# Global attention with heads on 64 rows of the array, and a sum over keys for four heads at a time

## The edit

`kz` becomes `kst`, with two heads to a tile and no zeros. Each score matmul reads 64 partitions: the even head rows 0 to 63, the odd head rows 64 to 127. An A event is two heads in two adjacent banks (0,1 or 4,5: a ring of two pairs), with one maximum over both. An S event is one head in one bank of a ring of three (2, 6, 7), with one exponential of up to 512 columns. A V event sums four heads instead of two, and there is one V for four S. The causal mask is added by two 64-row matmuls a head instead of one 128-row matmul. In the preparation the keys' eviction is one copy instead of two, and the memsets of `kz` are gone.

```diff
-        RING, BC = (0, 1, 2), 3
-        psB = [4, 6]
+        RING, SRING, BC = (0, 4), (2, 6, 7), 3
...
-        V_LAG, M_LAG, C_LAG = 2, 10, 5
+        V_LAG, M_LAG, C_LAG = 4, 10, 9
...
-                nc.gpsimd.memset(kz[:, :, g * G * P:(g + 1) * G * P].bitcast(f32), 0.0).then_inc(s_kz_zero, 1)
...
-                    if n > 3:
-                        act.wait_ge(s_b_pv, n - 3)
-                    sc.activation(pb[:, n % 4, :, 0:w], banks[:, psB[n % 2]:psB[n % 2] + 2, 0:w], ACT.Exp).then_inc(s_b_exp, 1)
+                    if n > 7:
+                        act.wait_ge(s_b_pv, (n - 8) // 4 + 1)
+                    sc.activation(pb[:, n % 8, 0:w], psum[SRING[n % 3]][:, 0:w], ACT.Exp).then_inc(s_b_exp, 1)
...
-                    ve.tensor_copy(kzv[0:64, 0], src[0:64])
-                    ve.tensor_copy(kzv[64:128, 1], src[64:128]).then_inc(s_m_kz, 1)
+                    ve.tensor_copy(kst[:, :, k * P:(k + 1) * P], src).then_inc(s_m_kst, 1)
...
-                    ve.tensor_reduce(mpart[:, 4 * CH[ch][0] + h, k, c:c + 1], ring_bank[ev, n][:, 0:w], AX.X, ALU.max).then_inc(s_a_max, 1)
+                    hd, b = 4 * CH[ch][0] + 2 * hp, ring_bank[ev, n]
+                    ve.tensor_reduce(mpart[:, hd:hd + 2, k, c], banks[:, b:b + 2, 0:w], AX.X, ALU.max).then_inc(s_a_max, 1)
...
-                    ins = te.matmul(bank[:, 0:w], qst[:, hd // 2, k * P:(k + 1) * P], kz[:, hd, 512 * c:512 * c + w],
-                                    start=True, stop=not diag, skip_group_check=True)
+                    for h in range(2):
+                        r = head_rows(h)
+                        last = te.matmul(psum[b + h][:, 0:w], qst[r, pair, k * P:(k + 1) * P], kst[r, pair, 512 * c:512 * c + w],
+                                         start=True, stop=not diag, skip_group_check=True)
                     if diag:
-                        ins = te.matmul(bank[:, w - P:w], identb[:], cmask[:, 0, :], start=False, stop=True, skip_group_check=True)
+                        for a in range(2):
+                            for h in range(2):
+                                r = head_rows(h)
+                                last = te.matmul(psum[b + h][:, w - P:w], half_id[r, a, :], cmask[r, 0, a, :], start=False, stop=a == 1, skip_group_check=True)
...
-                    if n > 1:
-                        pe.wait_ge(s_b_exp, n - 1)
-                    for h2 in range(2):
...
+                    if n > 2:
+                        pe.wait_ge(s_b_exp, n - 2)
+                    diag = j >= 4 * q
+                    r, pair, score = head_rows(h), 2 * g + h // 2, psum[SRING[n % 3]]
+                    last = te.matmul(score[:, 0:512 - lo], kst[r, pair, j * P:(j + 1) * P], qst[r, pair, 512 * q + lo:512 * (q + 1)],
+                                     start=True, stop=not diag, skip_group_check=True)
...
-                    for h in (2 * hp, 2 * hp + 1):
+                    for h in range(4):
                         last = te.matmul(psum[BC][32 * h:32 * h + VW, lo:512], vv[:, j, 4 * g + h, :],
-                                         pb[:, n % 4, h % 2, 0:512 - lo],
+                                         pb[:, 4 * (n % 2) + h, 0:512 - lo],
                                          start=j == 0, stop=j == 4 * q + 3, skip_group_check=True)
```

More of the change, by code:

```diff
@@ L129, in macaron_kernel @@
         s_m_qst = sem("m_qst")
-        s_m_kz = sem("m_kz")
+        s_m_kst = sem("m_kst")
         s_a_max = sem("a_max")
@@ L139, in macaron_kernel @@
         s_dve_link = sem("dve_link")
-        s_kz_zero = sem("kz_zero")
         s_m_KT = sem("m_KT")
@@ L169, in macaron_kernel @@
         shift = sb("shift", [P, 2, P])
-        masks = sb("masks", [P, 5, P], bf16)
-        wmask, cmask = masks[:, 0:3], masks[:, 3:5]
+        masks = sb("masks", [P, 9, P], bf16)
+        wmask, half_id = masks[:, 0:3], masks[:, 3:5]
+        cmask = masks[:, 5:9].rearrange("p (a s) k -> p a s k", a=2)
         nhalf = sb("nhalf", [P, 32])
@@ L181, in macaron_kernel @@
         psum = [banks[:, i, :] for i in range(8)]
-        RING, BC = (0, 1, 2), 3
-        psB = [4, 6]
-        ARENA = 38384
+        RING, SRING, BC = (0, 4), (2, 6, 7), 3
+        ARENA = 38128
         arena = sb("arena", [P, ARENA])
@@ L232, in macaron_kernel @@
         ffn_words = at[0]
+        mask_in = gl.rearrange("p a b -> p (a b)")[:, 0:9 * P].rearrange("p (n c) -> p n c", n=9)
         spare = xa[1][:, 1:, :].rearrange("p t d -> p (t d)")
@@ L238, in macaron_kernel @@
         bdm = spare[:, 14 * P:15 * P]
-        mask_in = spare[:, 9 * P:14 * P].rearrange("p (n c) -> p n c", n=5)
         yT = spare[:, 0:2 * G * P].rearrange("p (n c) -> p n c", n=2)
@@ L242, in macaron_kernel @@
         at[0] = 0
-        kz = view([P, MH, NTOK], bf16)
+        SW = MH * HD
+        msq = view([P, G, 2 * SW])
+        nb = view([P, 2, G, SW])
+        kst = view([P, MH // 2, NTOK], bf16)
         qst = view([P, MH // 2, NTOK], bf16)
@@ L246, in macaron_kernel @@
         shared = at[0]
-        SW = MH * HD
         wqk = view([P, 2, SW])
-        msq = view([P, G, 2 * SW])
         mqkg = view([P, G, 3 * SW])
@@ L255, in macaron_kernel @@
         mnt = view([P, G * 2 * MH])
-        nb = view([P, 2, G, SW])
         stk = view([P, 2, G, MH, 8, HD], bf16)
@@ L262, in macaron_kernel @@
         mr1 = view([P, 2, G, 2])
-        pb = view([P, 4, 2, 512])
+        pb = view([P, 8, 512])
         cT = view([P, 512])
@@ L288, in macaron_kernel @@
             for k in range(4 * q, 4 * q + 4):
-                for h in range(4):
-                    for c in range(q + 1):
+                for c in range(q + 1):
+                    for hp in range(2):
                         a_list.append(("A", len(a_units)))
-                        a_units.append((n, k, h, c))
+                        a_units.append((n, k, hp, c))
             a_list.append(("P", n))
@@ L306, in macaron_kernel @@
         a_due = {m: a_events.index(("P", m)) + 1 for m in range(len(CH))}
-        s_start = {m: sum(8 * (q + 1) for g, q in CH[:m]) for m in range(len(CH))}
-        MARGIN = 8
+        s_start = {m: sum(16 * (q + 1) for g, q in CH[:m]) for m in range(len(CH))}
+        MARGIN = 16
         credit = 0
@@ L318, in macaron_kernel @@
             for j in range(4 * q + 4):
-                for hp in range(2):
+                for h in range(4):
                     emit(("S", len(s_units)))
-                    s_units.append((n, j, hp))
+                    s_units.append((n, j, h))
                     done, now = len(a_events) - len(a_list), len(s_units)
@@ L328, in macaron_kernel @@
                         emit(a_list.pop(0))
-                    while v_next < len(s_units) - (0 if (n, j, hp) == (len(CH) - 1, 4 * q + 3, 1) else V_LAG):
+                    while 4 * v_next + 4 <= len(s_units) - (0 if (n, j, h) == (len(CH) - 1, 4 * q + 3, 3) else V_LAG):
                         emit(("V", v_next))
-                        ch, jj, hh = s_units[v_next]
-                        if (jj, hh) == (4 * CH[ch][1] + 3, 1):
+                        ch, jj, _ = s_units[4 * v_next]
+                        if jj == 4 * CH[ch][1] + 3:
                             v_last[ch] = v_next
@@ L344, in macaron_kernel @@
         ring = [e for e in sched if e[0] in "AMC"]
-        ring_bank = {e: psum[RING[i % len(RING)]] for i, e in enumerate(ring)}
+        ring_bank = {e: RING[i % len(RING)] for i, e in enumerate(ring)}
         ring_before = {e: ring[i - len(RING)] if i >= len(RING) else ("", 0) for i, e in enumerate(ring)}
@@ L730, in _ @@
                     act.wait_ge(s_m_mT, n + 1)
-                    src = ring_bank[ev, n].bitcast(bf16).rearrange("p (t c q) -> p c t q", t=G, c=2)
+                    src = psum[ring_bank[ev, n]].bitcast(bf16).rearrange("p (t c q) -> p c t q", t=G, c=2)
                     for r in (8 * MS, 64 + 8 * MS):
@@ L736, in _ @@
                 elif ev == "S":
-                    ch, j, hp = s_units[n]
+                    ch, j, h = s_units[n]
                     w = 512 - max(0, P * (j - 4 * CH[ch][1]))
                     act.wait_ge(s_b_score, n + 1)
-                    if n > 3:
-                        act.wait_ge(s_b_pv, n - 3)
-                    sc.activation(pb[:, n % 4, :, 0:w], banks[:, psB[n % 2]:psB[n % 2] + 2, 0:w], ACT.Exp).then_inc(s_b_exp, 1)
+                    if n > 7:
+                        act.wait_ge(s_b_pv, (n - 8) // 4 + 1)
+                    sc.activation(pb[:, n % 8, 0:w], psum[SRING[n % 3]][:, 0:w], ACT.Exp).then_inc(s_b_exp, 1)
                 elif ev == "E":
@@ L1036, in k_stack_ev @@
             def k_stack_ev(g):
-                dve.wait_ge(s_kz_zero, g + 1)
                 for t in range(G):
@@ L1041, in k_stack_ev @@
                     src = psum[2 + t % 2].bitcast(bf16).rearrange("p (c t) -> p c t", c=MH // 2)
-                    kzv = kz[:, :, k * P:(k + 1) * P].rearrange("p (c a) t -> p a c t", a=2)
```

(53 more changed lines are left out.)

## What the kernel has to compute

```python
def _L0_attn_ref(x, W_DQ, W_UQ, W_DKV, W_UKV, W_QR, W_KR, W_O, q_norm_w, k_norm_w):
    H, HD = 16, 8
    scale = HD ** (-0.5)
    xh = x.reshape(b, t, H, HD).transpose(0, 2, 1, 3)
    ...
    q = jnp.concatenate([q_c_norm, q_r], axis=-1)
    ...
    k = jnp.concatenate([k_c_norm, k_r], axis=-1)
    scores = jnp.einsum('bhqd,bhkd->bhqk', q, k) * scale
    causal = jnp.triu(jnp.full((t, t), -jnp.inf, dtype=scores.dtype), k=1)
    attn = jax.nn.softmax(scores + causal, axis=-1)
    ctx = jnp.einsum('bhqk,bhkd->bhqd', attn, v_c)
    out = jnp.einsum('bhtd,od->bhto', ctx, W_O)
```

## Baseline

| what | before |
|---|---|
| time, median of 3 (range) | 1550.93 us (1550.87 to 1551.33) |
| span of the profiled execution | 1548.8 us |
| PE busy | 1395.5 us (90%) |
| DVE busy | 1222.2 us (79%) |
| ACT busy | 1004.6 us (65%) |
| mean granted TensorE clock | 0.968 |
| PE's share of the chain of waits | 54% |
| of it lines 1423, 1382 and 1407 | 17%, 9%, 8% |

### One profiled run, no edit

The page is one execution under the profiler, slowest core; times in us unless marked ns, Lnnn a source line. Parts: engine busy times, 40 slices in busy tenths (PEclk is TensorE's granted clock), DMA queues, the critical chain, the costliest instruction groups (busy, mean ns, idle before and its releaser), DMA issues.

```text
span 1548.8 us, 26573 instructions
## 1 busy us (share of the span) xinstructions
PE 1395.5 (90%) x9466; PEld 762.8 (49%) x9466; DVE 1222.2 (79%) x2406; ACT 1004.6 (65%) x2375; POOL 546.5 (35%) x417
## 2 busy tenths in 40 slices
PE   4999899999954789999999999999969999999988
PEld 2777656777623423322333322222336766676665
DVE  7999878999769778776567776655379998799985
ACT  2889839998336334555555555555649997499982
POOL 5777537776245000000000000000057775467761
PEclk9999999999978799999999999999979999999999
DMA  6000000000000000000000100000000000000000
GB/s 198 2 1 2 2 1 1 2 1 1 1 4 1 1 1 1 1 0 1 1 1 0 55 1 0 1 0 1 1 1 2 1 1 1 1 2 1 1 2 28
DMA packets 11721, 12.64 MB, mean 8 GB/s; under 512 B 2941, under 2 KB 10791, under 8 KB 11335
## 3 DMA queue, kind: packets, MB, share of 16 engines
q1 hardware_dynamic: 11527, 10.82, 2.1%
q0 software_dynamic: 64, 0.13, 0.1%
HBM read 9.90 MB, written 1.05 MB: 7 GB/s over the span
## 4 chain that ended last, share of the span: by engine, by line
PE 54%; DVE 24%; issue 10%; ACT 2%; POOL 1%; DVEq 0%; POOLq 0%; ACTq 0%
PE banks L1423 17%; PE banks L1382 9%; PE banks L1407 8%; PE banks L1128 7%; DVE arena L809 5%; DVE arena L815 4%; PE banks L1252 2%; PE banks L1255 2%; PE banks L1124 2%; DVE arena L857 2%; DVE arena L796 2%; PE banks L1264 2%; DVE arena L800 2%; DVE arena L1061 1%; PE banks L1410 1%
## 5 line engine op out<-in xcount | busy, mean ns | idle before, releaser
L1061 DVE TENSOR_REDUCE arena<-banks 128x1 f32<-128x512 f32 (+3 forms) x640 | 369.6, 608 | 178.4 <-PE banks L1382 105.5
L742 ACT ACTIVATE arena<-banks 128x1024 f32<-128x1024 f32 (+3 forms) x320 | 285.9, 896 | 258.9 <-PE banks L1407 162.4
L1423 PE MATMUL banks<-arena 128*16 128x512 f32 (+3 forms) x1280 | 292.0, 535 | 4.6 <-issue 3.4
L415 POOL TENSOR_TENSOR rstd<-mv,nhalf 128x4 f32<-128x4 f32 x12 | 12.2, 1019 | 651.6 <-DVE mv L774 651.6
L1382 PE MATMUL banks<-arena 128*128 128x512 bf16 (+3 forms) x640 | 219.1, 357 | 11.1 <-DVE arena L1061 7.0
L452 POOL TENSOR_TENSOR arena<-arena,nhalf 128x16 f32<-128x16 f32 x64 | 187.3, 2926 | 5.3
L553 ACT ACTIVATE arena<-banks,arena 128x128 f32<-128x128 f32 x512 | 179.8, 377 | 12.4 <-DVE arena L827 11.3
L1407 PE MATMUL banks<-arena 128*128 128x512 bf16 (+3 forms) x640 | 179.3, 351 | 4.2 <-ACT arena L733 4.2
L1382 PEld LDWEIGHTS banks<-arena 128*128 128x128 bf16 x640 | 60.3, 98 | 229.9 <-DVE arena L1061 173.9
L445 POOL TENSOR_TENSOR arena<-arena 128x512 f32<-128x512 f32 x64 | 81.7, 1277 | 191.4 <-DVE arena L800 191.4
L1128 PEld LDWEIGHTS banks<-arena 128*128 128x128 f32 x1024 | 138.8, 196 | 4.8
(11 more groups left out here) (171 smaller groups left out, 2537.1 us busy)
## 6 DMA issues: line engine op xcount, KB each, us to landing
arena<-c_rot SPq DMA_DIRECT2D x1, 2048.0 KB, 8.2
wqkv<-L_ffn_wqkv SPq DMA_DIRECT2D x2, 768.0 KB, 6.9
arena<-c_rot SPq DMA_DIRECT2D x1, 1536.0 KB, 8.6
xm<-L_attn_x SPq DMA_DIRECT2D x2, 512.0 KB, 4.8
out<-xm SPq DMA_DIRECT2D x4, 256.0 KB, 2.3
w<-L_ffn_w SPq DMA_DIRECT2D x2, 341.0 KB
arena<-c_rot SPq DMA_DIRECT2D x1, 512.0 KB, 5.8
xa<-m_factors SPq DMA_DIRECT2D x1, 512.0 KB, 8.0
```

The lines of the kernel that those rows point to most:

```text
L742: sc.activation(pb[:, n % 4, :, 0:w], banks[:, psB[n % 2]:psB[n % 2] + 2, 0:w], ACT.Exp).then_inc(s_b_exp, 1)
L1061: ve.tensor_reduce(mpart[:, 4 * CH[ch][0] + h, k, c:c + 1], ring_bank[ev, n][:, 0:w], AX.X, ALU.max).then_inc(s_a_max, 1)
L1423: last = te.matmul(psum[BC][32 * h:32 * h + VW, lo:512], vv[:, j, 4 * g + h, :], pb[:, n % 4, h % 2, 0:512 - lo], start=j == 0, stop=j == ...
```

## Measured

New time over old: 0.9078, so faster.

The change took the kernel from 1550.9 us to 1407.89 us (median of 4 runs, 1407.53 to 1409.09): a ratio of 0.9078, 95% interval 0.9065 to 0.9091, 143 us less. The profiled execution's span went from 1548.8 to 1407.1 us.

What follows compares the result with a forecast made beforehand. The prediction took TensorE to bound the 612 us stage, then three engines near 390 us plus 65 us to give 455, 157 less. With 5 us of preparation, 1550.9 - 157 - 5 = 1389; it predicted 1390 us, in 1345 to 1455.

Steps and rivals of the forecast that it cites:

- Four heads of V overlap like two: V matmuls on TensorE: two heads already overlap, four would likewise, so covered time goes from 292 to about 146 us.
- The scores: A and S matmuls, about 125 us each: A's two heads overlap, 62 us; S gains little; TensorE roughly 400 us.
- The other engines: In the stage, VectorE has 390 us, about 340 of it maxima; ScalarE 380 us, about 340 of it exponentials.
- the one from the engines to the stage: Three engines near 390 us, not fully overlapping, plus 65 us allowed: stage of 455 us, 157 less.
- The preparation: Before the stage: a copy of 0.7 us per tile and the memsets go, partly on its path, 5 us.
- The way to the other side: Neither V heads nor 64-row halves overlap further; TensorE keeps 612 us, doubles masks, waits: about 1570 us; slower given 0.05.

## Review

### Why the prediction was nearly right

The prediction was 1390 us for a measured 1407.9. The size missed by 18 us, and the mechanism held: TensorE sets the stage of the global attention, more of its matmuls overlap after the change, and the other engines take back a part of the gain.

**Main cause.** TensorE was busy for 594.1 of the 613 us of the stage. After the change its matmuls cover 402.6 us, and the stage takes 476 us. Two things do it. With the sum over keys (V) put back to two heads at a time, the kernel took 1465.5 us, 57.6 more than the changed one. With the scores (A and S) put back to 128 rows it took 1439.5, 31.6 more, of which about 5 are the longer preparation. With both put back it took 1551.3, the time of before. Measured from that last kernel the sum alone gives 111.8 us and the 64-row scores alone 85.9, together 143.4. The event sizes, rings and lags gave nothing by themselves while TensorE had its old work.

**Four heads of V overlap like two.** The prediction took V's 292 us to 146; it was 150.7. The reading was that 1280 records of 535 ns cover 292 us and so overlap already. A part of that ratio of 2.35 is no packing: eight records over the full array, of 605 ns each, cover 3.70 us, a ratio of 1.31. The step from 2.35 to 4.61 is the packing that the change added, and it came as predicted:

```profile
L1333 PE MATMUL banks<-bd,xa 128*128 128x512 f32 x8 | 3.7, 605 | 3.0 <-ACT xa L663 3.0
```

**The scores.** The prediction gave A 62 us of saving and S little, and TensorE 400 us in all; the stage shows 402.6. The parts were split otherwise. With V at two heads, 64-row scores took TensorE from 588.8 to 499.9 us, 89 us; with V at four, from 449.9 to 402.6, 47 us. S takes part in it: 166 of its 640 matmuls start within 15 ns of an A matmul, and none on record does with 128-row scores. No run isolates what S gains. The overlap, and not the shorter contraction, makes the difference: with both heads on the same 64 rows, at nearly full clock, 352 V records fitted into the last 120 us of the stage, with 128 rows 360, with the heads on different halves 376.

**The other engines.** The prediction put VectorE at 390 and ScalarE at 380 us; they were busy 364.8 and 336.7. One exponential of 512 columns lasts 597 to 607 ns, but four in a row take 2.06 us, 515 ns each; the prediction multiplied the length instead of the pace.

**The step that was mis-sized** is the one from the engines to the stage: three engines of about 390 us and 65 us for imperfect overlap, 455 us. Measured: 476. TensorE, the busiest, was busy 402.6 us, which the prediction itself had put at roughly 400 before it went on with 390; that is 13 us of the 21. The idle time on top was 73 us instead of 65, the other 8, although VectorE and ScalarE were lighter than predicted, which should have made it smaller. Of the 73 us, 28.6 are waits of A for a maximum and 25.6 waits of S for an exponential. With the maxima over half of the columns, 137 us less VectorE work, the kernel took 1378.1 us, 29.8 less; with the exponentials over half, 104 us less, 1387.2, 20.7 less. So a microsecond of either engine is worth 0.2 us on average: they hold TensorE up in turn, through one ordered list with three banks for S and two pairs of banks for A. Each time the wait for the lightened engine fell and that for the other stayed or rose. How much more banks would give was not tried.

**The clock, which the prediction left out.** The first 45 us of the stage ran at a mean granted clock of 0.81 before, 0.62 in the changed kernel, and 0.85 with the halved maxima (V records alone, then the clock):

```profile
515.00:560.00 45.00, 7.00 (x36) 1.10 (x36) 0.81 0.00 1
```

```profile
509.00:554.00 45.00, 3.85 (x24) 0.42 (x24) 0.62 0.00 1
```

```profile
508.00:553.00 45.00, 6.08 (x56) 0.92 (x56) 0.85 0.01 1
```

What the lower clock cost by itself no run isolates. It matters for the 0.2 us above. Up to its 56th V record the stage took 59.8 us in the changed kernel and 44.6 with the halved maxima, where VectorE was lighter and the clock was higher. The rest took 416.2 and 402.0 us, so there 117 us less VectorE work were worth 14 us, 0.12 us each.

**The preparation.** The prediction gave it 5 us. A begins 5.7 us earlier (509.3 against 515.0), and 4.7 us later again when the memsets and the second copy are put back.

**The way to the other side** was no further overlap and 1570 us. It did not come true. With the heads of a pair on the same 64 rows the scores lost their overlap and the kernel took 1544.1 us, but that does not bear the rival out: by an estimate only about 32 us of the 136 lost are overlap and some 100 are the clock, which stood at 0.80 in the mean of that stage.

### What to carry to other kernels

Before costing a change that packs small matmuls, divide the sum of the record lengths by the covered time, and compare the ratio with that of the same kind of matmul one behind another over the full array: here 2.35 for two heads against 1.31 for none packed. Count the packed groups too, since each cost about 0.19 us at its ends.

Put matmuls with short contractions on different halves of the rows, so that neighbours in the program can run together.

When two changes relieve the same engine, don't add their gains: 111.8 and 85.9 us came to 143.4. About 42 of the 54 us that are missing are in TensorE's covered time, which falls less the second time, and the rest in its idle time, as it went from 97% of the stage to 85% and waits for the other engines came in.

### What the runs showed of the hardware

- TensorE can be busy all the time and still run at the lower clock: 60 of 60 us busy at 0.50 with 64-row matmuls that all used rows 0 to 63; seven executions had mean clocks of 0.892 to 0.906 over the whole kernel, against 0.958 to 0.962 in the changed one. With the score matmuls split over both halves TensorE covered less (52.8 of 60 us from 640 to 700 us) and the clock was 1.00; with 128-row matmuls 56.4 of 60 at 1.00. The only edit against the split was which rows the odd heads used, and with them their data. What in it lowers the clock stays open.
- Four float32 matmuls with 16 output columns each, on four column groups, cost as much as two: 1.05 and 1.04 us at 512 columns. Over the full array four took 3.70 us.
- Two 64-row matmuls of 512 columns on different halves of the rows take 0.39 us together, on the same half 0.60.
- Between the score matmuls and a V event some 90 ns go on the way in and about 95 ns on the way out (309 and 525 ns from start to start before the change, where matmuls of one kind follow after about 220 and 430).
- A maximum over two banks is one instruction of 1221 ns for 1,024 columns, and one bank was 688 ns: 155 ns saved for each pair.
